# Tokens shifted by transfers and re-ordered rounds in a two-layer feed-forward

**Trace summary.** One profiled execution on the slowest core, in us unless ns is written; L12 is line 12 of the kernel. 1 busy time (PEld: TensorE's weight loads), 2 busy tenths in 40 slices (PEclk: granted clock), 3 DMA queues, 4 the chain that ended last, 5 costly groups with the idle time before them and its releaser, 6 DMA issues.

```text
span 913.2 us, 21743 instructions
## 1 busy us (share of the span) xinstructions
PE 862.6 (94%) x8607; PEld 701.1 (77%) x8607; DVE 659.9 (72%) x1030; ACT 625.8 (69%) x1362; POOL 553.6 (61%) x311
## 2 busy tenths in 40 slices
PE   5999999997999999999989987999999999989996
PEld 4877877785788888888877765788888888877664
DVE  6345454538998999999854457898999999964555
ACT  2455555463788788788867754888788788867663
POOL 3615445425777777677643566677777677654675
PEclk9799999999999999999999999999999999999998
DMA  7200100101122211111110001122111211110001
GB/s 250 67 1 24 35 25 1 24 1 36 25 48 49 48 38 44 42 37 37 38 25 12 13 0 36 26 48 49 43 40 40 48 37 38 37 25 1 23 24 46
DMA packets 28852, 33.77 MB, mean 37 GB/s; under 512 B 6312, under 2 KB 17490, under 8 KB 28498
## 3 DMA queue, kind: packets, MB, share of 16 engines
q1 hardware_dynamic: 26866, 29.91, 13.5%
q10 hardware_dynamic: 1888, 2.49, 0.8%
HBM read 9.05 MB, written 2.10 MB: 12 GB/s over the span
## 4 chain that ended last, share of the span: by engine, by line
PE 78%; DVE 9%; issue 5%; ACT 4%; POOL 3%; DMA 0%; POOLq 0%; DVEq 0%; ACTq 0%
PE ps L1688 7%; PE ps L1738 7%; PE ps L1698 6%; PE ps L1619 6%; PE ps L1674 6%; PE ps L1721 6%; PE ps L1620 4%; PE ps L1621 4%; PE ps L1655 3%; PE ps L833 2%; PE ps L1715 2%; PE ps L1745 2%; PE ps L1749 2%; PE ps L1746 2%; PE ps L1762 2%
## 5 line engine op out<-in xcount | busy, mean ns | idle before, releaser
L1108 POOL TENSOR_TENSOR rn<-ss,mhalf 128x16 f32<-128x16 f32 x64 | 186.2, 2910 | 30.0 <-DVE ss L1412 29.3
L1242 ACT ACTIVATE prb<-ps,nmx 128x128 f32<-128x128 f32 x512 | 138.6, 391 | 1.0 <-DVE nmx L1435 0.9
L1217 ACT ACTIVATE pT<-ps 128x512 f32<-128x512 f32 x128 | 77.8, 608 | 66.4 <-PE ps L1688 66.3
L1103 POOL TENSOR_TENSOR tcos<-spent_main,spent_rest 128x1024 f32<-128x1024 f32 x32 | 76.1, 2377 | 61.8 <-DVE qkn L1420 56.8
L1103 POOL TENSOR_TENSOR qkr<-rc,rs 128x1024 f32<-128x1024 f32 x32 | 76.0, 2376 | 57.4 <-DVE qkn L1420 57.4
L1619 PE MATMUL ps<-wqkv_main,hT_rest 128*128 128x512 f32 x192 | 88.3, 460 | 6.1 <-ACT tsin L1226 4.3
L1435 DVE TENSOR_REDUCE nmx<-ps 128x4 f32<-128x512 f32 x128 | 82.2, 684 | 14.8 <-PE ps L1721 14.8
L1688 PE MATMUL ps<-ident,prb 128*128 128x128 f32 x512 | 82.8, 285 | 0.3 <-ACT oT L1204 0.3
L1738 PEld LDWEIGHTS ps<-VA,pT 128*64 128x64 f32 x1024 | 64.5, 137 | 21.7 <-issue 21.6
L1127 POOL TENSOR_TENSOR hid_rest<-hid,hid_main 128x512 fp32r<-128x512 f32 x48 | 61.9, 1301 | 28.6 <-ACT hid_main L1287 28.6
L1620 PE MATMUL ps<-wqkv_rest,hT_main 128*128 128x512 f32 x192 | 76.6, 399 | 0.0
(11 more groups left out here) (210 smaller groups left out, 2270.2 us busy)
## 6 DMA issues: line engine op xcount, KB each, us to landing
VA<-VB SPq DMA_DIRECT2D x128, 130.0 KB, 2.3
hT<-XS SPq DMA_DIRECT2D x32, 128.0 KB, 2.3
out<-VB SPq DMA_DIRECT2D x8, 256.0 KB, 2.3
XS<-in_L_ffn_wqkv SPq DMA_DIRECT2D x2, 768.0 KB, 4.3
xin<-in_L_attn_x SPq DMA_DIRECT2D x3, 512.0 KB, 4.0
rel_q<-in_c_rel ACTq DMA_DIRECT2D x1, 1024.0 KB, 7.7
XS<-in_c_rot SPq DMA_DIRECT2D x1, 1024.0 KB
w<-in_L_ffn_w SPq DMA_DIRECT2D x1, 682.0 KB
```

The lines of the kernel that those rows point to most:

```text
L1103: nc.gpsimd.tensor_tensor(qkr[l], rc[l], rs[l], ALU.add).then_inc(add_r, 1)
L1108: nc.gpsimd.tensor_tensor(rn16[:, n % 2, :], ss16[:, n % 2, :], mhalf[:], ALU.pow).then_inc(rn_r, 1)
L1242: last = nc.scalar.activation(prb[:, n % 2, k, :], ps[:, BS + f, h * P:(h + 1) * P], ACT.Exp, bias=nmx[:, k:k + 1])
```

**Timings so far.**

| | before |
|---|---|
| time, median of 3 runs | 913.82 us (913.65 to 914.5) |
| time of the profiled execution, its span | 915.08 us, 913.2 us |
| TensorE matmul busy | 862.6 us, 94% |
| VectorE busy | 659.9 us, 72% |
| ScalarE busy | 625.8 us, 69% |
| GpSimd busy | 553.6 us, 61% |
| mean granted TensorE clock | 0.982 of full speed |

**Computes.**

```python
def shift_token(t):                    # second half of the features from the token before
    t1, t2 = jnp.split(t, 2, axis=-1)
    t2 = jnp.pad(t2, ((0, 0), (1, 0), (0, 0)))[:, :-1]
    return jnp.concatenate([t1, t2], axis=-1)
def _layer(x, wqkv, qs, ksc, wo, lg, lb, w1, b1, w2, b2):
    h = shift_token(x)
    q, k, v = jnp.split(h @ wqkv, 3, axis=-1)          # 8 heads of 64
    q, k = rotary_xpos(l2norm(q) * qs, l2norm(k) * ksc)
    x = x + local_attention(q, k, v) @ wo              # windows of 64
    h = shift_token(x)
    mu = h.mean(-1, keepdims=True)
    var = h.var(-1, keepdims=True)
    h = (h - mu) / jnp.sqrt(var + 1e-05) * lg + lb
    a, g = jnp.split(h @ w1 + b1, 2, axis=-1)          # 341 wide each
    return x + (a * gelu(g, approximate=False)) @ w2 + b2
for l in range(2):
    x0 = _layer(x0, ...)
out = layernorm(x + x0)
```

**Patch.** The shifted tokens `h2` are no longer written by GpSimd and ScalarE but by two transfers a chunk, into memory of `XS` that is not in use at that time; they are issued on the queue of SP, up to two rounds ahead. In every round but the first of a layer, TensorE centres chunk c+2 first, and the other engines' orders follow. In the turn, steps change places. The rotations, squares and sums of layer 1's first three tiles are placed in other rounds or other places within them. ScalarE gets tables loaded by tiny activations of their own. The last chunk of layer 1 is projected back in a bank of its own.

```diff
-    h2 = sb("h2", [P, 2, CH])
+    spare = sb("spare", [P, 2, CH])
...
+    h2 = tuple(XS[:, b, 1:T + 1].rearrange("p (a n) -> p a n", a=2) for b in (2 * B - 1, B))
...
+    def back_bank(l, c):
+
+        return 2 if (l, c) == (L - 1, M - 1) else BW2
...
             sp.dma_start(VA[0:W, n % 4], VB[0:W, n % 4]).then_inc(va_own[n % 4], 16)
             sp.dma_start(VA[W:P, (n + 1) % 4], VB[W:P, n % 4]).then_inc(va_bef[n % 4], 16)
+        def shifted_tokens(l, c):
+
+            g, (b, o) = l * M + c, place(c)
+            sp.wait_ge(x1_r, l * N + max(TC * (c + 1), l * NT))
+            if c >= 2:
+                sp.wait_ge(ce_mm, g - 1)
+            sp.dma_start(h2[l][0:D // 2, c % 2, :], X1[0:D // 2, b, o:o + CH]).then_inc(h2_r[c % 2], 16)
+            sp.dma_start(h2[l][D // 2:D, c % 2, :], X1[D // 2:D, b, o - 1:o - 1 + CH]).then_inc(h2_r[c % 2], 16)
+
         def store(c):
             b, o = c // NC, c % NC * TC
...
             sp.dma_start(out_v[:, b:b + 1, o:o + TC, :], zo[:, c % 2:c % 2 + 1]).then_inc(s_out[c % 2], 16)
         sp.wait_ge(qb_r, B * NC)
+        shifted(0, 0)
+        shifted(0, 1)
         for l in range(L):
-            shifted(l, 0)
-            shifted(l, 1)
             for n in range(N):
                 if n % TC == 1 and n // TC + 2 < M:
                     shifted(l, n // TC + 2)
+                if n in (N - 8, N - 7):
+                    shifted_tokens(l, n - (N - 8))
                 values(l, n)
-        for c in range(M):
-            store(c)
+            shifted_tokens(l, 2)
+            shifted_tokens(l, 3)
+            for c in range(M):
+                if c + 4 < M:
+                    shifted_tokens(l, c + 4)
+                if l == 0 and c < 2:
+                    shifted(1, c)
+                if l and c >= 2:
+                    store(c - 2)
+        store(M - 2)
+        store(M - 1)
         for p in range(2):
             sp.wait_ge(s_out[p], 16 * M // 2)
...
-        def shifted_tokens(l, c):
-
-            b, o = place(c)
-            pool.wait_ge(x1_r, l * N + TC * (c + 1))
-            pool.wait_ge((add_r, rn_r)[c], (l + 1) * N)
-            nc.gpsimd.tensor_copy(h2[0:D // 2, c % 2, :], X1[0:D // 2, b, o:o + CH]).then_inc(h2_r, 1)
-            nc.gpsimd.tensor_copy(h2[D // 2:D, c % 2, :], X1[D // 2:D, b, o - 1:o - 1 + CH]).then_inc(h2_r, 1)
-            pool.wait_ge(h2_r, 2 * (l * M + c) + 2)
...
             j = t + 4
             if 0 <= j < N:
                 add_parts(l, j)
-                if j == N - 1:
-                    shifted_tokens(l, 0)
                 power(l, j)
         def round(l, c):
             if l == 0 and c == 2:
                 split(1, 0)
-            if l == 0 and c == 5:
-                power(1, 0)
+            if l == 0 and c == 6:
+                power(1, 1)
             if l == 1 and c + 1 < M:
                 join(c + 1)
             if c + 2 < M:
                 rstd(l, c + 2)
             if c + 1 < M:
                 rest_of_hidden(l, c + 1, 0)
+                if l == 0 and c in (3, 5):
+                    add_parts(1, (c - 3) // 2)
+                if l == 0 and c == 4:
+                    power(1, 0)
                 rest_of_hidden(l, c + 1, 1)
+                rest_of_hidden(l, c + 1, 2)
                 if l == 1 and c:
                     sum_rstd(c - 1)
-                rest_of_hidden(l, c + 1, 2)
-            if l == 0 and c in (3, 5):
-                add_parts(1, (c - 3) // 2)
-            if l == 0 and c == 6:
-                power(1, 1)
         first_steps = last_batch["pool"]
         first_steps(lambda t: attend(0, t))
...
-        def shifted_tokens(l, c):
-
-            b, o = place(c)
-            act.wait_ge(x1_r, l * N + TC * (c + 1))
-            act.wait_ge(ce_mm, l * M + c - (0 if c == 2 else 1))
-            nc.scalar.activation(h2[0:D // 2, c % 2, :], X1[0:D // 2, b, o:o + CH], ACT.Copy).then_inc(h2_r, 1)
-            nc.scalar.activation(h2[D // 2:D, c % 2, :], X1[D // 2:D, b, o - 1:o - 1 + CH], ACT.Copy).then_inc(h2_r, 1)
...
+        def load_table(k, func):
+
+            nc.scalar.activation(table[:, k:k + 1], mean1[:], func).then_inc(table_set, 1)
...
                 squares(l, t + 4)
             if t in (N - 4, N - 3):
                 squares_of_centred(l, t - (N - 4))
+            if t == N - 3:
+                main_of_norm(l, 0)
             if 0 <= t + 1 < N:
                 keep_pT(l, t + 1, 1)
             if 0 <= t + 3 < N:
                 values(l, t + 3)
-            if t == N - 3:
-                main_of_norm(l, 0)
             if 0 <= t + 2 < N:
                 exps(l, t + 2)
         def turn(l):
             output(l, N - 2)
-            keep_pT(l, N - 1, 0)
-            keep_pT(l, N - 1, 1)
             if l == 0:
                 act.wait_ge(hid_set, 1)
+            load_table(l, ACT.Gelu)
+            keep_pT(l, N - 1, 0)
+            gelu(l, 0, 0)
+            keep_pT(l, N - 1, 1)
             main_of_norm(l, 1)
-            gelu(l, 0, 0)
+            main_of_hidden(l, 0, 0)
             output(l, N - 1)
             gelu(l, 0, 1)
-            main_of_hidden(l, 0, 0)
-            shifted_tokens(l, 2)
+            main_of_hidden(l, 0, 1)
             gelu(l, 0, 2)
-            main_of_hidden(l, 0, 1)
             main_of_hidden(l, 0, 2)
         def round(l, c):
             ahead, mid = c + 2 < M, c + 1 < M
             if c and ahead:
-                shifted_tokens(l, c + 2)
-            if mid:
-                gelu(l, c + 1, 0)
-            if ahead:
                 keep_centred(l, c + 2)
                 squares_of_centred(l, c + 2)
             if mid:
+                gelu(l, c + 1, 0)
+            if c == 0:
+                keep_centred(l, 2)
+                squares_of_centred(l, 2)
+            if mid:
                 main_of_hidden(l, c + 1, 0)
+            if l == 0 and c in (3, 5):
+                squares(1, (c - 3) // 2)
             if l == 0 and c == 6:
                 values(1, 0)
+            if l == 1 and c and mid and ahead:
+                squares_of_sum(c - 1)
             if mid:
                 gelu(l, c + 1, 1)
-                main_of_hidden(l, c + 1, 1)
-            if l == 1 and c:
-                squares_of_sum(c - 1)
-            if mid:
-                gelu(l, c + 1, 2)
             if ahead:
                 main_of_norm(l, c + 2)
             if mid:
+                main_of_hidden(l, c + 1, 1)
+                gelu(l, c + 1, 2)
+                if l == 0 and c == 6:
+                    squares(1, 2)
+                    load_table(2, ACT.Exp)
                 main_of_hidden(l, c + 1, 2)
+            if l == 1 and c and not (mid and ahead):
+                squares_of_sum(c - 1)
             if l == 0 and c == 1:
                 shifted_main(1, 0)
-            if l == 0 and c in (3, 5):
-                squares(1, (c - 3) // 2)
             if l == 0 and c == 7:
                 queries_keys(1, 0)
                 values(1, 1)
-                squares(1, 2)
                 exps(1, 0)
         last_batch["act"](lambda t: attend(0, t))
...
         def keep_centred(l, c):
             dve.wait_ge(ce_mm, l * M + c + 1)
+            dve.wait_ge(add_r, (l + 1) * N)
             nc.vector.tensor_copy(hc[:, c % 2, :], ps[:, norm_bank(c), :]).then_inc(hc_r, 1)
...
             norm(l, 0)
             residual(l, N - 3)
             largest(l, N - 1)
+            rest_of_norm(l, 0)
+            output(l, N - 2)
             variance(l, 1)
-            output(l, N - 2)
-            rest_of_norm(l, 0)
+            residual(l, N - 2)
+            hidden(l, 0, 0)
             norm(l, 1)
-            residual(l, N - 2)
             output(l, N - 1)
             rest_of_norm(l, 1)
-            hidden(l, 0, 0)
             hidden(l, 0, 1)
+            hidden(l, 0, 2)
             residual(l, N - 1)
-            hidden(l, 0, 2)
         def round(l, c):
             ahead, mid = c + 2 < M, c + 1 < M
+            if l == 0 and c in (3, 5):
+                rotate(1, (c - 3) // 2)
+            if l == 0 and c in (4, 6):
+                sum_squares(1, (c - 4) // 2)
+            if c and ahead:
+                variance(l, c + 2)
             if mid:
                 hidden(l, c + 1, 0)
+            if c == 0:
+                variance(l, 2)
+            if l == 1 and c >= 2 and mid:
+                scale_sum(c - 2)
+            if l == 0 and c == 5:
+                scale(1, 0)
             if l == 0 and c == 6:
-                sum_squares(1, 1)
-            if ahead:
-                variance(l, c + 2)
+                rotate(1, 2)
+            if c and ahead:
+                norm(l, c + 2)
             if mid:
                 hidden(l, c + 1, 1)
-            if ahead:
-                norm(l, c + 2)
-            if l == 1 and c:
+            if c == 0:
+                norm(l, 2)
+            if c and ahead:
+                rest_of_norm(l, c + 2)
+            if l == 1 and c and mid and ahead:
                 sum_variance(c - 1)
```

(98 more changed lines are left out.)

**Outcome.** The kernel now needs 1.5% less time.

| | before | after |
|---|---|---|
| time, median | 913.97 us (913.65 to 914.5, 4 runs) | 900.57 us (899.3 to 900.78, 4 runs) |
| span of the profiled execution | 913.2 us | 898.9 us |
| TensorE matmul busy | 862.6 us, 94% | 860.0 us, 96% |
| ScalarE busy | 625.8 us | 611.0 us |
| GpSimd busy | 553.6 us | 545.4 us |

The ratio is 0.985, 95% interval 0.9833 to 0.9867: 13.4 us less. TensorE's busy time hardly moves; what went is time in which it stood still or ran slow. Executions of one kernel differ among themselves: the spans of the kernel before lie between 911.9 and 913.2 us, and the profiled one is the longest of them, so 14.3 us stand between the two profiled spans and 13.4 us between the medians.

A forecast was written before the change was run, and what follows sets the result against it. TensorE was taken as the limit, busy nearly throughout the feed-forward rounds; its idle stretches and the slow clock after them could be won. Gains of 19 us less 2 us for new waits left 17 us: 897 us, range 890 to 907 us.

The forecast's parts named there:

- the seam between the layers: Seam to layer 1: third tile's rotation and squares one round earlier overlap with matmuls; 4 us plus 1.5 us of clock.
- layer 1's rounds: Layer 1's rounds of 10.57 us, some 9.7 us of TensorE work: norm chain first saves about 0.8 us in each of six, 5 us.
- The stall on the shifted tokens: Layer 0: centring's wait for ScalarE's copy goes by transfers and rotations at a round's head; 3.4 us plus 1.5 us of clock.
- The clock: TensorE's slow clock after idling, in layer 0 and at the seam to layer 1: 1.5 us won back at each.
- The rounds of layer 0 without a stall: Layer 0's rounds without a stall: norm chain started first gives perhaps 1.5 us.
- The turns: Two turns lose ScalarE's and GpSimd's copies, and the last chunk is centred earlier: about 2 us together, an estimate.
- New waits: New waits in the fixed orders, as VectorE takes a 2.4 us rotation ahead of the hidden product: 2 us against the gain.
- The slower case: Heads of VectorE's rounds delay hidden products; TensorE waits some 2 us in each of 14 rounds, clock drops: 925 us; slower 0.07.

**Why the prediction was right, and which of its sums were off.**

**The forecast.** It said 897 us, with a range of 890 to 907 us; the kernel went from 913.97 to 900.57 us. The direction and the kind of gain were right: TensorE's stalls and the slow clock behind them went. It forecast 17 us and 13.4 us came. Two terms were too large, the seam between the layers and layer 1's rounds.

**The main cause.** It is the work of layer 1's first three tiles (rotations, squares, sums), put in other rounds and places of layer 0's feed-forward, and next to it the transfers in place of the copies. The new places alone, with all copies kept, took the kernel from 914.20 to 905.23 us; the transfers alone took it from 913.76 to 907.45 us; both together, with every other order as before, gave 900.57 us, which is the changed kernel's time. With the old places put back the changed kernel took 908.62 us. What else the change re-orders gives about as much as it costs.

**The stall on the shifted tokens.** TensorE's centring waited 3.4 us for ScalarE's copy of the shifted tokens in a round of layer 0. The prediction took these 3.4 us and 1.5 us of clock off and gave them to transfers and rotations jointly. Both are gone: VectorE's additions of chunks 3 and 4 stood 12.90 us apart and now stand 8.50 us apart. Either cure removes that wait. With the transfers alone none is left for the copy, but the norm's squares wait in ScalarE's queue behind those of the layer 1 tile and hold TensorE 1.7 us, and the clock still averages 0.67 in one stretch of 5 us. With the places alone the copy runs as long as before and nothing waits long for it. The copy was the last of a line. What held the line was VectorE's rotation at the end of a round, for which ScalarE's squares ahead of the copy waited 2.71 us.

**The seam.** At the seam, the last rounds of layer 0 in which layer 1's attention begins, TensorE waited 4.35 us for ScalarE's squares of layer 1's third tile. The forecast was 4 us and 1.5 us of clock. TensorE's idle time fell from 4.2 us of one stretch to 1.18 and 1.67 us of two, and the clock stayed full. So the waits gave about 1.4 us and not 4. From VectorE's addition of chunk 5 to tile 27 of layer 1 the kernel took 245.99 us before and takes 242.67 us now, 3.3 us less in place of 5.5. The term was too large because it let the wait go to nothing. Of what is left, 1.7 us are for ScalarE's copy of the keys, behind its exponentials. The other 1.2 us, for the last hidden piece, come in part from the change itself, which puts a table load of 1.28 us ahead of that piece on ScalarE: in the kernel with the transfers and the new places alone, where the load comes later, TensorE waits 0.62 us there. The prediction gave as reason that the third tile's rotation came only in the last round. The trace before adds what it stood behind there: VectorE's scaling of the second tile, which had waited for GpSimd's power until 565.25 us.

**The clock.** Before, six stretches of 5 us between 440 and 600 us were below full clock; after, none. The steps between matmuls of 512 columns in the chain were 0.43 us behind a stall and 0.23 to 0.24 us otherwise, in keeping with half of the rate. The Trainium skill, "TensorE: Matmul & The Clock Gate", Part 1, names two clocks, 1.2 GHz after idling and 2.4 GHz when busy. The traces agree: in the changed kernel with the old places the granted clock was 0.50, the level of 1.2 GHz, for 5 us behind a wait of 4.92 us, and 1.00 in nearly all of the feed-forward. Counting slow clock as a cost apart from the wait was right. A short wait does not decide it alone: behind a wait of 1.04 us in layer 0's turn the clock fell to 0.77 in the kernel before and stayed full with the places alone, where the turn is the same.

**The rounds of layer 0 without a stall.** Forecast: perhaps 1.5 us from starting the norm first. With the norm put back in second place the rounds from chunk 1 to chunk 7 took 1.6 us more (53.79 against 52.23 us), so this term held.

**Layer 1's rounds.** Forecast: 0.8 us of each of six rounds, 5 us in all, from 10.57 us a round and some 9.7 us of TensorE work. Measured: 10.02 us, 0.55 us a round in the four middle ones, 2.2 us, and 1.0 us in the one before them (10.26 to 9.24 us), so 3.2 us at most, as part of the 1.0 us is only moved there from the turn before it. The step that failed is the sum of work as a floor: the chain still leaves TensorE for VectorE's last hidden product and ScalarE's copy and squares of the centred tokens. The count was off too, since the order changes in five rounds of a layer and not in six. Half of what came is not from the order: with the norm second but transfers kept a round took 10.27 us, the same as with the transfers alone. The prediction had read the norm's rest, ending at 872.13 us, as what stands ahead of the next centring. Two rows of the timeline before say otherwise: the rest released a matmul of the projection ahead of it, and the centring at 873.43 us began 0.05 us after ScalarE's copy.

```profile
872.19 0.51 PE L1749 MATMUL ps<-hn_rest,w_main 128*128 128x512 f32 x1 [0.57 <-DVE hn_rest L1466]
872.75 0.63 ACT L1252 ACTIVATE h<-X 64x512 f32<-64x512 f32 x1
```

**The turns.** In the two turns the last tiles of attention are mixed with the first chunks. Forecast: 2 us, from the copies that go. The two turns with their first two rounds gave 2.4 and 1.4 us, and some 1.1 us of the 2.4 are the clock of one execution. The transfers alone gave 2.7 and 1.9 us there. What takes part of it back is not the new order of the turns: with that kept and the norm second the same stretches took 48.43 and 49.90 us, with the old turns 48.77 and 49.86 us. It is the norm first, with 49.00 and 50.36 us.

**New waits.** The prediction set 2 us against the sum and named VectorE's rotation ahead of the hidden product. That place was wrong, and that the size came near is luck. 1.2 us were lost at the end of layer 1, where VectorE's addition of chunk 6 starts 2.05 us after its matmuls in place of 0.70 us, behind a sum that waits for ScalarE, and about 0.5 us in each of the two starts.

**The slower case.** Hidden products held back by what stands at the heads of VectorE's rounds, 2 us in each of 14, did not come about: no wait of TensorE on a hidden product of VectorE shows in layer 0's rounds after the change.

**What to carry to other kernels.**

When an engine waits for a short copy, look at what stands ahead of the copy in its queue and what that waits for: the wait was 3.4 us for a copy of 1.25 us, and moving the work that held the queue (all steps of three tiles together) was worth more (9.0 us) than taking the copies away (6.3 us). Look for places for fill-in work of the next stage where it stands behind nothing that waits, and for its last piece a round before it is needed; here both were done at once, so their shares are not known. The same holds for small helpers: a table load of 1.28 us, issued early but ahead of a piece that TensorE needs, came with a longer wait for that piece and gained nothing. Try the parts of a large re-ordering one by one: here two of them gave all of it, and the others cancelled.

**What the runs showed of the hardware that was not expected.**

VectorE's subtraction for the norm's rest, two inputs in SBUF, takes 0.69 us in the median and took 2.10 and 2.34 us in two rounds of the changed kernel. VectorE's and GpSimd's timelines of it (start, us, instruction):

```profile
541.65 2.34 DVE L1483 TENSOR_TENSOR hn_rest<-hn,hn_main 128x512 fp32r<-128x512 f32 x1
```

```profile
541.04 2.39 POOL L1131 TENSOR_TENSOR tcos<-spent_main,spent_rest 128x1024 f32<-128x1024 f32 x1
543.40 1.74 POOL L1146 TENSOR_TENSOR hid_rest<-hid,hid_main 128x512 fp32r<-128x512 f32 x1
```

Both long ones began while GpSimd's addition of 2.4 us ran and ended after it (543.99 against 543.43 us, 524.24 against 523.69 us). In the kernel before the longest was 1.09 us; with the new places alone two took 1.82 and 1.83 us, so they come with the new places. The profile shows such time as busy and not as a wait. The Trainium skill, "SBUF — State Buffer", "SBUF: two separate sides", says that VectorE and GpSimd share a pair of ports as an exclusive lock, which a VectorE operation with two SBUF inputs also takes against a GpSimd operation that reads SBUF. The traces agree: each of the two outlasts GpSimd's addition by some 0.55 us, nearly its own usual length, and GpSimd's subtraction behind it, begun before VectorE's ended, took 1.74 and 1.75 us in place of 1.29 us. That a lock is the cause was not tried by an experiment of its own, and what it cost the kernel is not known.
